# The order of row maxima and scores in a causal attention stage of a two-layer block

## The chip, the cores and the metric

The kernel runs on one NeuronCore of a Trainium2 chip. The metric is the device time of one execution in microseconds (us). Before the change it is 3237.61 us, the median of three runs (3233.86 to 3251.02).

## The reference

The whole program is a two-layer block over `x` of shape 2 x 1024 x 256: a mixture of experts, causal attention, a second attention with a side bias and a convolutional feed-forward, and then a second layer of the same kind. The change lies in the first layer's causal attention, which has 16 heads of 16 columns over 1024 tokens and two batches. Cut to what matters:

```python
q = (y @ Wq) * 16 ** -0.5            # y: 2 x 1024 x 256, split into 16 heads of 16
k, v = split(y @ Wkv)
s = q @ k.T                          # 1024 x 1024 per head and batch
s = where(causal, s, -inf)
p = exp(s - max(s, -1)) / sum(exp(s - max(s, -1)), -1)
out = (p @ v) @ Wo
```

The row maximum has to be known before the exponentials are taken, so the kernel computes the scores twice: once to find the maxima, and once, transposed and with the maximum already subtracted inside the matmul, for the exponentials.

## The kernel before

The attention is done in 8 units `u`: four groups of four heads, two batches each. A unit has 8 blocks `qb` of 128 queries, in a lower half G=0 (blocks 0 to 3) and an upper half G=1 (blocks 4 to 7). The steps of all units stand in one list, made by `attn0_order` (L1206), and every engine walks through that list in `stage_attn0` (L1276) and takes the steps that concern it. The steps are:

- `open` and `max` (L1466 to L1488): one maxima job. TensorE multiplies 128 queries with the keys up to the diagonal (L1482) and adds the causal mask with two small bf16 matmuls (L1485). For the lower half one job holds two heads, for the upper half one head, whose keys take two matmuls. The result goes to one of two slots `m.S` (8 jobs for G=0 and 16 for G=1 in each unit); VectorE reduces it (L1604 for two heads, L1607 for one). A job may start once VectorE is through with the job two slots earlier.
- `turn` (L1489): TensorE transposes the maxima of a half, VectorE cuts them into a high and a low part (L1612, L1614), and SyncE writes both as rows of the query tile (L1379). The scores of that half wait for those rows.
- `scores` (L1494): for a key block `kb` and a head, TensorE computes the transposed scores of the live queries (L1504), with two mask matmuls on the diagonal blocks (L1508). ScalarE takes the exponential (L1547). Three banks turn around.
- `attend` (L1510): four heads' exponentials times the values (L1518), on all 128 rows. One stands behind the scores of the next key block.
- `save`, `den`, `spread`: the sums are copied, inverted and spread, and the output is scaled (L1554, L1526, L1534, L1629).

A segment is what stands between two attends: the four scores of one key block, and the maxima jobs that the order puts among them. G=0 has 4 segments, G=1 has 8. The live queries of a score are 512 columns up to the first diagonal block and then 384, 256 and 128.

Units alternate between rows 0 to 63 and rows 64 to 127 of the array (`rows_of`, L1330): unit `u`'s scores and unit `u + 1`'s maxima, which the order puts beside each other, use different rows. The three code places that set the order are `maxima` (L1211), which lists a half's jobs from the largest query block to the smallest, `score` (L1230), which hands out as many list entries per score as the half's list has for its segments, and `alone` (L1254), which puts jobs where no scores stand, in unit 0 only. A `turn` is put four steps after the last job of its half (`TURN_AFTER`, L1208).

Of the kernel before, what the change touches and what calls it, by code (L numbers as in the profile page):

```python
# [20 lines left out]
QB = S // P  # L21
# [40 lines left out]
def hold(engine, taken):  # L62

    engine.sem_inc(taken, 1)
# [1140 lines left out]

def attn0_order(units):  # L1206

    TURN_AFTER = 4  # L1208
    steps, late, waiting, turns = [], [], None, []

    def maxima(u, G):  # L1211
        jobs = []
        for qb in range(4 * G + 3, 4 * G - 1, -1):
            for first in (range(4) if G else range(0, 4, 2)):
                jobs += [("open", u, qb, first), ("max", u, qb, first)]
        return jobs

    def measure(queue):
        job = queue.pop(0)
        steps.append(job)  # L1220
        if not any(x[1:3] == job[1:3] or x[2] // 4 == job[2] // 4 and x[1] == job[1] for x in queue):
            turns.append([TURN_AFTER, ("turn", job[1], job[2] // 4)])

    def turn_due(all_of_them=False):
        for x in turns:
            x[0] -= 1
        while turns and (all_of_them or turns[0][0] <= 0):
            steps.append(turns.pop(0)[1])

    def score(u, G, queue):  # L1230
        nonlocal late, waiting
        total, given, n = len(queue), 0, (4 * G + 4) * 4
        for kb in range(4 * G + 4):
            for h in range(4):
                steps.append(("scores", u, G, kb, h))
                given += 1
                while queue and (total - len(queue)) * n < total * given:
                    measure(queue)
                turn_due()
            due, late = late, []  # L1240
            for step in due:
                steps.append(step)
                if step[0] == "den":
                    late.append(("spread", step[1]))
            if waiting is not None:
                steps.append(("attend",) + waiting)
                if waiting[2] == 4 * waiting[1] + 3:
                    steps.append(("save", 2 * waiting[0] + waiting[1]))
                    late.append(("den", 2 * waiting[0] + waiting[1]))
            waiting = (u, G, kb)  # L1250
        while queue:
            measure(queue)

    def alone(queue, n):  # L1254
        for _ in range(n):
            measure(queue)

    lower, upper = maxima(0, 0), maxima(0, 1)
    alone(lower, len(lower))
    alone(upper, 4)  # L1260
    turn_due(True)
    alone(upper, 4)
    score(0, 0, upper)
    lower, upper = maxima(1, 0), maxima(1, 1)
    alone(lower, 4)
    turn_due(True)
    alone(lower, 12)
    score(0, 1, upper)
    for u in range(1, units):
        for G in range(2):  # L1270
            score(u, G, maxima(u + 1, G) if u + 1 < units else [])
    last = 2 * units - 1
    return steps + [("attend",) + waiting] + late + [("save", last), ("den", last), ("spread", last)]


def stage_attn0(nc, m, d):  # L1276
# [44 lines left out]
    steps = attn0_order(U)  # L1321
# [19 lines left out]
    with nc.Block() as block:  # L1341
# [88 lines left out]
        def _(pe):  # L1430
# [28 lines left out]
            def slot(step):  # L1459
                k = slot_of[step]  # L1460
                if k >= 2:
                    pe.wait_ge(used, k - 1)
                return m.S[k % 2]

            for step in steps:
                if step[0] in ("open", "max"):  # L1466
                    _, u, qb, first = step
# [1 line left out]
                    half = slice(low_row, low_row + HALF)  # L1469
                    second, L = int(step[0] == "max"), (qb + 1) * P  # L1470
                    if step[0] == "open":
                        if qb == 3 and first == 0:
                            pe.wait_ge(stacked[u % 4], 16 * (9 * (u // 4 + 1) + u // 4))
                        out = slot(("max", u, qb, first))
                    else:
                        out = m.S[slot_of[step] % 2]
                    h = first + second if qb < 4 else first
# [11 lines left out]
                elif step[0] == "turn":  # L1489
                    _, u, G = step  # L1490
# [3 lines left out]
                elif step[0] == "scores":  # L1494
                    _, u, G, kb, h = step
# [14 lines left out]
                elif step[0] == "attend":  # L1510
                    _, u, G, kb = step
# [45 lines left out]
        def _(dve):  # L1557
# [34 lines left out]
            for step in steps:  # L1592
                if step[0] not in ("max", "turn", "den", "spread"):
                    continue
                k = slot_of[step]
                src = m.S[k % 2]
                dve.wait_ge(made, k + 1)
                if step[0] == "max":
                    _, u, qb, first = step
                    L, col = (qb + 1) * P, first * 4 + qb % 4  # L1600
                    if first == 0 and qb % 4 == 3 and u >= 1:
                        dve.wait_ge(made, slot_of[("turn", u - 1, qb // 4)] + 1)
                    if qb < 4:
                        nc.vector.tensor_reduce(mx[0][:, col:col + 5:4], src[:, :].rearrange("p (h n) -> p h n", n=GRP)[:, :, 0:L],  # L1604
                                                AX.X, ALU.max).then_inc(used, 1)
                    else:
                        nc.vector.tensor_reduce(mx[1][:, col:col + 1], src[:, 0:L], AX.X, ALU.max).then_inc(used, 1)  # L1607
                elif step[0] == "turn":
                    _, u, G = step
                    if u >= 1:  # L1610
                        dve.wait_ge(max_rows[G], 32 * u)
                    nc.vector.tensor_scalar(r(m_high[G][:, :]), src[0:16, 0:P], -1.0, None, ALU.mult).then_inc(max_cut, 1)  # L1612
                    dve.wait_ge(max_cut, 2 * (2 * u + G) + 1)
                    nc.vector.scalar_tensor_tensor(r(m_low[G][:, :]), src[0:16, 0:P], -1.0, m_high[G][:, :],  # L1614
                                                   ALU.mult, ALU.subtract).then_inc(max_cut, 1)
                    dve.wait_ge(max_cut, 2 * (2 * u + G) + 2)
                    hold(nc.vector, used)
                elif step[0] == "den":
                    gi = step[1]
                    if gi >= 2:  # L1620
                        dve.wait_ge(widened, gi - 1)
                    nc.vector.reciprocal(rinv[gi % 2][:, :], src[:, 0:16]).then_inc(inverted, 1)
                    dve.wait_ge(inverted, gi + 1)
                    hold(nc.vector, used)
                elif step[0] == "spread":
                    gi = step[1]
                    u, G = divmod(gi, 2)
                    tokens = u % B * S + G * GRP
                    nc.vector.tensor_tensor(OT[:, u // B, tokens:tokens + GRP], OS[gi % 2][:, :], src[:, 0:GRP],  # L1629
                                            ALU.mult).then_inc(normed, 1)  # L1630
                    dve.wait_ge(normed, gi + 1)
                    hold(nc.vector, used)
# [1832 lines left out]
```

## Time and profile before

| what | value |
|---|---|
| median of three runs | 3237.61 us |
| the profiled execution: its own time | 3237.61 us |
| its span | 3235.9 us |
| TensorE busy over the span | 2933.6 us (91%) |
| VectorE busy over the span | 1896.2 us (59%) |
| ScalarE busy over the span | 1575.5 us (49%) |
| maxima and scores of this attention stage | 258 to 632 us from the start |
| there: TensorE, VectorE, ScalarE busy | 350.89, 202.81, 175.94 us |
| there: granted TensorE clock | 0.78 of full |

The profiled execution is the median one of the three. In the tables, PE is TensorE's matmuls, DVE is VectorE, ACT is ScalarE. A matmul's duration in the trace contains its latency, so the distance between two starts, and not the duration, is what one costs in a row. The granted clock is 1.00 (2.4 GHz) or 0.50 (1.2 GHz).

### The profile page before, as it was taken

Reading aid. Unit: us, or ns where it says so; the run is one execution under the profiler, and the core shown is the slowest. Engines: PE = TensorE matmul, PEld = TensorE weight load, DVE = VectorE, ACT = ScalarE, POOL = GpSimd, SP = SyncE. Lnnn points to the kernel's source line nnn. Section 1 sums busy time; section 2 is a strip of 40 time slices with the busy share of each in tenths; the row PEclk is TensorE's granted clock in tenths of the full one; section 3 lists DMA queues with packets and bytes.
Section 4 is the critical chain, followed back from the end, with each engine's and each line's share of the span. In section 5 each row is a group of like instructions: output and inputs, shape, how many; then the busy total and the mean of one; then the engine's idle time right before and its main releaser. Section 6 shows DMA issues by size and latency. Waiting matters only on the chain. (4 is left out here: it accounts for less than half of the span.)

```text
span 3235.9 us, 51056 instructions
## 1 busy us (share of the span) xinstructions
PE 2933.6 (91%) x17691; PEld 2021.5 (62%) x17693; DVE 1896.2 (59%) x4558; ACT 1575.5 (49%) x3849; POOL 377.5 (12%) x728
## 2 busy tenths in 40 slices
PE   7959999999999999848799999988999999959996
PEld 5635555555777778334577777854577777836664
DVE  5455666256777676777577777335677777332223
ACT  4401555435666662654466666233566666213331
POOL 4550000001111110000000000000011111012222
PEclk8976888799999999879899999998999999979998
DMA  4434420045434431004522231005553443341112
GB/s 126 119 105 101 57 42 2 24 153 186 148 116 144 137 104 40 1 20 130 153 79 71 67 86 45 19 2 170 184 156 114 143 142 103 118 158 33 33 33 93
DMA packets 240562, 304.07 MB, mean 94 GB/s; under 512 B 26875, under 2 KB 184699, under 8 KB 240174
## 3 DMA queue, kind: packets, MB, share of 16 engines
q1 hardware_dynamic: 233158, 281.27, 29.5%
q0 software_dynamic: 7152, 19.54, 2.1%
q8 instruction: 146, 2.39, 0.3%
q14 instruction: 106, 0.87, 0.1%
HBM read 227.12 MB, written 73.21 MB: 93 GB/s over the span
## 5 line engine op out<-in xcount | busy, mean ns | idle before, releaser
L2451 ACT ACTIVATE cond_p<-cond_p,cond_negm 128x128 f32<-128x128 f32 (+7 forms) x768 | 593.2, 775 | 408.7 <-DVE cond_negm L2482 407.8
L2432 PE MATMUL ps_o<-cond_pt,cond_v 128*64 128x256 f32 (+1 forms) x3840 | 478.2, 370 | 4.9
L2412 PE MATMUL ps_s<-cond_k_high,cond_q_high 128*128 128x512 f32 (+5 forms) x1152 | 440.8, 388 | 16.2 <-DVE cond_negm L2482 8.0
L2482 DVE CUSTOM_DVE_ANT_0 cond_p<-ps_s,cond_side,cond_null_scores 128x128 f32<-128x128 f32 (+7 forms) x512 | 403.7, 811 | 28.5 <-PE ps_s L2413 23.5
L2413 PE MATMUL ps_s<-cond_k_both,cond_q_both 128*128 128x512 f32 (+5 forms) x1152 | 395.6, 345 | 0.0
L2422 PE MATMUL ps_t<-ident,cond_p 128*128 128x128 f32 x2304 | 348.8, 281 | 6.8 <-ACT cond_pt L2456 4.8
L2432 PEld LDWEIGHTS ps_o<-cond_pt,cond_v 128*64 128x64 f32 x3840 | 237.4, 136 | 180.1 <-issue 89.6
L2422 PEld LDWEIGHTS ps_t<-ident,cond_p 128*128 128x128 f32 x2304 | 249.9, 140 | 105.9 <-issue 77.4
L2412 PEld LDWEIGHTS ps_s<-cond_k_high,cond_q_high 128*128 128x128 f32 x1152 | 221.0, 192 | 38.8 <-DVE cond_negm L2482 21.8
L2490 DVE COPY cond_pt<-ps_t 128x512 f32<-128x512 f32 (+1 forms) x240 | 140.4, 585 | 165.9 <-PE ps_t L2422 164.2
L2456 ACT COPY cond_pt<-ps_t 128x512 f32<-128x512 f32 x384 | 220.0, 573 | 20.2 <-PE ps_t L2422 20.1
L2413 PEld LDWEIGHTS ps_s<-cond_k_both,cond_q_both 128*128 128x128 f32 x1152 | 223.3, 194 | 5.0
L1547 ACT ACTIVATE attn_pt<-ps_t 128x512 f32<-128x512 f32 (+3 forms) x256 | 120.4, 496 | 215.6 <-PE ps_t L1508 140.5
L2482 DVE CUSTOM_DVE_ANT_0 cond_p<-ps_s,cond_toep,cond_null_scores 128x128 f32<-128x128 f32 (+7 forms) x256 | 201.7, 810 | 24.9 <-DMA cond_toep<-distance_bias 12.3
L2390 POOL COPY cond_rb<-cond_rinv 128x256 f32<-128x256 f32 x192 | 76.7, 399 | 1165.4 <-DVE cond_rinv L2508 1165.4
L2490 DVE COPY cond_pt<-ps_o 128x512 f32<-128x512 f32 (+1 forms) x240 | 140.0, 584 | 96.3 <-PE ps_o L2422 96.1
L2422 PE MATMUL ps_o<-ident,cond_p 128*128 128x128 f32 x1152 | 186.0, 277 | 2.4 <-ACT cond_pt L2456 2.4
L1482 PE MATMUL ps_s<-attn_k,attn_q 64*128 64x512 f32 (+3 forms) x384 | 171.5, 496 | 17.5 <-DVE attn_max L1607 8.4
L1607 DVE TENSOR_REDUCE attn_max<-ps_s 128x1 f32<-128x1024 f32 (+3 forms) x128 | 127.3, 1022 | 75.5 <-PE ps_s L1485 75.0
L1120 PE MATMUL ps_s<-cond_wo,attn_out 128*128 128x256 f32 x768 | 167.5, 379 | 0.0
L1120 PEld LDWEIGHTS ps_s<-cond_wo,attn_out 128*128 128x128 f32 x768 | 145.4, 190 | 19.5
L2422 PEld LDWEIGHTS ps_o<-ident,cond_p 128*128 128x128 f32 x1152 | 131.8, 141 | 39.2 <-issue 35.8
(511 smaller groups left out, 4886.6 us busy)
## 6 DMA issues: line engine op xcount, KB each, us to landing
mqa_q_halves<-cond_q_cut SPq DMA_DIRECT2D x96, 512.0 KB, 4.8
cond_q_both<-mqa_q_halves SPq DMA_DIRECT2D x384, 128.0 KB, 3.2
cond_q_high<-mqa_q_halves SPq DMA_DIRECT2D x192, 128.0 KB, 3.0
cond_side<-in_fside_16xSxS SPq DMA_DIRECT2D x32, 512.0 KB, 7.0
moe_experts<-in_L_ffn_W SPq DMA_DIRECT2D x16, 1024.0 KB, 12.2
cond_side<-in_fside_16xSxS SPq DMA_DIRECT2D x32, 448.0 KB, 5.4
cond_side<-in_fside_16xSxS SPq DMA_DIRECT2D x32, 384.0 KB, 5.1
cond_side<-in_fside_16xSxS SPq DMA_DIRECT2D x32, 320.0 KB, 4.6
```

The source lines that it names most:

```text
L1120: last = nc.tensor.matmul(m.SH[t % 4][:, 0:D], proj.heads[:, c, t * P:(t + 1) * P], proj.w[:, c, :], start=(c == 0), stop=(c == n - 1))
L1482: last = nc.tensor.matmul(out[:, at_ + lo:at_ + hi], queries, r(KS[i][half, h, lo:hi]), start=True, stop=not ends)
L1547: nc.scalar.activation(PT[chunk % PTS][:, h, s0:GRP], scores_in[i % TN][:, s0:GRP], ACT.Exp).then_inc(exped, 1)
L1607: nc.vector.tensor_reduce(mx[1][:, col:col + 1], src[:, 0:L], AX.X, ALU.max).then_inc(used, 1)
L2412: nc.tensor.matmul(out, c32(a.Q1[i][:, h, s * P:(s + 1) * P]), c32(a.K1[:, keys]), start=True, stop=False)
L2413: last = nc.tensor.matmul(out, c32(a.Q2[i][:, h, s * P:(s + 1) * P]), c32(a.K2[:, keys]), start=False, stop=True)
L2422: last = nc.tensor.transpose(out[:, r * P:(r + 1) * P], probs(u, r, kb, kb + 1), m.ident[:, :])
L2432: last = nc.tensor.matmul(sums[u % ON][h * HD:(h + 1) * HD, s0 * P:2 * P], a.V[:, b * QB + kb, :], PT[c % PT_SLOTS][:, (2 * h + s0) * P:(h ...
L2451: nc.scalar.activation(p, p, ACT.Exp, bias=negm[u % SMALL][:, r:r + 1], scale=-1.0, accum_out=rsum[u % SMALL][:, r:r + 1]).then_inc(exped, 1)
L2456: nc.scalar.copy(o, i).then_inc(by_act, 1)
L2482: nc.vector.tensor_tensor_reduce(out=probs(u, r, 0, q + 1), in0=m.S[k % 2][:, row_offset(L):row_offset(L) + L], in1=toep_back(u, h, L) if ...
L2490: nc.vector.tensor_copy(o, i).then_inc(by_dve, 1)
```

## The change

`attn0_order` is written anew. Outside it, two conditions name query block 0 in place of 3 as the first of a unit, since the order of the jobs is turned round. The steps themselves, their number and what each computes stay; only their places in the list move.

```diff
-    TURN_AFTER = 4
-    def maxima(u, G):
-        jobs = []
-        for qb in range(4 * G + 3, 4 * G - 1, -1):
-            for first in (range(4) if G else range(0, 4, 2)):
+    def maxima(u):
+        jobs, turn = [], None
+        for qb in range(QB):
+            for first in (range(0, 4, 2) if qb < 4 else range(4)):
                 jobs += [("open", u, qb, first), ("max", u, qb, first)]
-        return jobs
...
-                while queue and (total - len(queue)) * n < total * given:
-                    measure(queue)
-                turn_due()
+                if turn is not None and len(jobs) == turn:
+                    jobs.append(("turn", u, 0))
+            if qb == 3:
+                turn = len(jobs) + 6
+        return jobs + [("turn", u, 1)]
+
+    def share(job):
+        if job[0] == "turn":
+            return 0
+        return job[2] + 1 if job[2] < 4 else 4 if job[0] == "open" else job[2] - 3
...
+    for u in range(units):
+        queue = upper if u == 0 else maxima(u + 1) if u + 1 < units else []
+        given, taken, pace = 0, 0, 1.1 if u else 2.8
         for G in range(2):
-            score(u, G, maxima(u + 1, G) if u + 1 < units else [])
+            if u == 0 and G == 1:
+                steps += queue
+                queue, given, taken, pace = maxima(1), 0, 0, 1.5
+            for kb in range(4 * G + 4):
+                live = min(4, 4 * G + 4 - kb)
+                for h in range(4):
+                    steps.append(("scores", u, G, kb, h))
+                    given += live
+                    while queue and taken < pace * given:
+                        taken += share(queue[0])
+                        steps.append(queue.pop(0))
```

The new order runs through a unit's jobs from the smallest query block to the largest, as one list for both halves. Each job is weighed by its blocks of 128 keys, each score by its live blocks, and jobs are handed out so that their weight keeps to 1.1 times that of the scores. The turn of the lower half stands three jobs of the upper half behind the last lower job; the turn of the upper half stands directly behind that half's last job. For units 1 to 6, whose scores stand beside the next unit's maxima, this gives these jobs per segment:

| segment | G0 kb0 | 1 | 2 | 3 | G1 kb0 | 1 | 2 | 3 | 4 | 5 | 6 | 7 |
|---|---|---|---|---|---|---|---|---|---|---|---|---|
| jobs before | 2 | 2 | 2 | 2 | 2 | 2 | 2 | 2 | 2 | 2 | 2 | 2 |
| their query blocks | 3 | 2 | 1 | 0 | 7 | 7 | 6 | 6 | 5 | 5 | 4 | 4 |
| jobs after | 5 | 2 | 1 | 0 | 4 | 3 | 3 | 2 | 2 | 2 | 0 | 0 |
| their query blocks | 0, 0, 1, 1, 2 | 2, 3 | 3 | - | 4 | 5 | 5, 6, 6 | 6 | 7 | 7 | - | - |

Unit 0 before: its own 8 lower jobs and 4 upper jobs stand ahead of any score (two of the four behind the turn), its other 12 upper jobs stand with its own lower scores, then unit 1's 8 lower jobs stand alone, and unit 1's upper jobs with unit 0's upper scores. After: only its own 8 lower jobs stand alone; its 16 upper jobs stand with its own lower scores, and all 24 jobs of unit 1 stand in the first seven segments of its upper scores (6, 3, 5, 4, 3, 2 and 1).

The next two pieces are from TensorE's queue at the start of unit 2's upper scores. The tiles `attn_k_3628` and `attn_q_3626` hold units 2 and 3 here, each in its half of the rows: unit 2's scores stand under `L1504` (before) or `L1489` (after), and unit 3's maxima under `L1482` or `L1467`. First the order of before, the first segment:

```order
L1504 MATMUL ps_t<-attn_q_3626,attn_k_3628 128x512
L1482 MATMUL ps_s<-attn_k_3628,attn_q_3626 128x512
L1504 MATMUL ps_o<-attn_q_3626,attn_k_3628 128x512
L1482 MATMUL ps_s<-attn_k_3628,attn_q_3626 128x512
L1485 MATMUL ps_s<-attn_mask,attn_unit 128x128 x2
L1504 MATMUL ps_t<-attn_q_3626,attn_k_3628 128x512
L1482 MATMUL ps_s<-attn_k_3628,attn_q_3626 128x512
L1493 MATMUL ps_s<-ident,attn_max_3653 16x128
L1504 MATMUL ps_t<-attn_q_3626,attn_k_3628 128x512
L1482 MATMUL ps_s<-attn_k_3628,attn_q_3626 128x512
L1485 MATMUL ps_s<-attn_mask,attn_unit 128x128 x2
```

Then the same segment's end in the order of after:

```order
L1489 MATMUL ps_o<-attn_q_3626,attn_k_3628 128x512
L1467 MATMUL ps_s<-attn_k_3628,attn_q_3626 128x128
L1470 MATMUL ps_s<-attn_mask,attn_unit 128x128 x2
L1467 MATMUL ps_s<-attn_k_3628,attn_q_3626 128x512
L1489 MATMUL ps_t<-attn_q_3626,attn_k_3628 128x512
L1467 MATMUL ps_s<-attn_k_3628,attn_q_3626 128x128
L1470 MATMUL ps_s<-attn_mask,attn_unit 128x128 x2
L1478 MATMUL ps_s<-ident,attn_max_3653 16x128
L1467 MATMUL ps_s<-attn_k_3628,attn_q_3626 128x512
L1489 MATMUL ps_t<-attn_q_3626,attn_k_3628 128x512
L1467 MATMUL ps_s<-attn_k_3628,attn_q_3626 128x128
L1470 MATMUL ps_s<-attn_mask,attn_unit 128x128 x2
```

Where two jobs (four large matmuls) stood beside four scores, four jobs (eight large matmuls) now stand.

The last segment of the same upper scores, in TensorE's queue of before, with the attends around it:

```order
L1518 MATMUL ps_o<-attn_pt_3630,attn_va 32x384 x4
L1504 MATMUL ps_o<-attn_q_3626,attn_k_3628 128x128
L1508 MATMUL ps_o<-attn_unit,attn_mask 128x128 x2
L1482 MATMUL ps_s<-attn_k_3628,attn_q_3626 128x512
L1504 MATMUL ps_t<-attn_q_3626,attn_k_3628 128x128
L1508 MATMUL ps_t<-attn_unit,attn_mask 128x128 x2
L1482 MATMUL ps_s<-attn_k_3628,attn_q_3626 128x128
L1485 MATMUL ps_s<-attn_mask,attn_unit 128x128 x2
L1504 MATMUL ps_t<-attn_q_3626,attn_k_3628 128x128
L1508 MATMUL ps_t<-attn_unit,attn_mask 128x128 x2
```

And in that of after:

```order
L1503 MATMUL ps_o<-attn_pt_3630,attn_va 32x384 x4
L1489 MATMUL ps_o<-attn_q_3626,attn_k_3628 128x128
L1493 MATMUL ps_o<-attn_unit,attn_mask 128x128 x2
L1489 MATMUL ps_t<-attn_q_3626,attn_k_3628 128x128
L1493 MATMUL ps_t<-attn_unit,attn_mask 128x128 x2
L1489 MATMUL ps_t<-attn_q_3626,attn_k_3628 128x128
L1493 MATMUL ps_t<-attn_unit,attn_mask 128x128 x2
L1489 MATMUL ps_o<-attn_q_3626,attn_k_3628 128x128
L1493 MATMUL ps_o<-attn_unit,attn_mask 128x128 x2
L1503 MATMUL ps_o<-attn_pt_3631,attn_va 32x256 x4
```

The maxima matmuls have left this segment; only the unit's own scores stand between the two attends.

## Rows read from the trace of the kernel before

**Rows 1.** The page: the span.

```profile
span 3235.9 us, 51056 instructions
```

**Rows 2.** Busy time by stretch: stretch, length, busy us (instructions) per engine, clock, DMA.

```profile
258.00:632.00 374.00, 350.89 (x2759) 199.91 (x2759) 202.81 (x256) 175.94 (x400) 9.19 (x15) 0.78 0.23 34
...
469.60:506.30 36.70, 33.44 (x348) 18.93 (x346) 25.08 (x33) 21.48 (x51) 1.23 (x2) 1.00 0.32 47
506.30:546.30 40.00, 37.39 (x348) 21.48 (x347) 25.53 (x33) 21.77 (x52) 1.23 (x2) 0.87 0.01 2
...
604.00:628.00 24.00, 24.00 (x97) 10.32 (x94) 0.69 (x1) 10.13 (x21) 0.13 (x1) 0.50 0.00 1
```

**Rows 3.** Waits of PE's matmuls from 258 to 632 us: total, times, longest.

```profile
PE ps_s L1482 <- DVE attn_max L1607: 8.4, 8, 1.2
PE ps_s L1482 <- DVE attn_max L1604: 7.4, 9, 1.0
```

**Rows 4.** The timeline of PE at full clock: start, length, engine, line, operation.

```profile
335.77 0.50 PE L1482 MATMUL ps_s<-attn_k,attn_q 64*128 64x512 f32 x1
...
336.47 0.50 PE L1482 MATMUL ps_s<-attn_k,attn_q 64*128 64x512 f32 x1
...
338.40 0.38 PE L1504 MATMUL ps_t<-attn_q,attn_k 64*128 64x256 f32 x1
338.41 0.50 PE L1482 MATMUL ps_s<-attn_k,attn_q 64*128 64x512 f32 x1
338.63 0.28 PE L1508 MATMUL ps_t<-attn_unit,attn_mask 64*128 64x128 bf16 x2
338.72 0.36 PE L1504 MATMUL ps_o<-attn_q,attn_k 64*128 64x256 f32 x1
...
339.00 0.50 PE L1482 MATMUL ps_s<-attn_k,attn_q 64*128 64x512 f32 x1
...
339.83 0.85 PE L1518 MATMUL ps_o<-attn_pt,attn_va 128*32 128x384 f32 x8
...
355.32 0.50 PE L1504 MATMUL ps_t<-attn_q,attn_k 64*128 64x512 f32 x1
...
355.66 0.39 PE L1504 MATMUL ps_o<-attn_q,attn_k 64*128 64x512 f32 x1
```

**Rows 5.** The timeline of PE at half clock, the stage's first jobs and first score.

```profile
263.05 0.66 PE L1482 MATMUL ps_s<-attn_k,attn_q 64*128 64x384 f32 x1
...
263.71 0.56 PE L1482 MATMUL ps_s<-attn_k,attn_q 64*128 64x256 f32 x1
...
264.27 0.56 PE L1482 MATMUL ps_s<-attn_k,attn_q 64*128 64x256 f32 x1
...
266.14 0.45 PE L1482 MATMUL ps_s<-attn_k,attn_q 64*128 64x128 f32 x1
...
266.60 0.45 PE L1482 MATMUL ps_s<-attn_k,attn_q 64*128 64x128 f32 x1
...
268.09 1.20 PE L1482 MATMUL ps_s<-attn_k,attn_q 64*128 64x512 f32 x2
...
269.29 1.20 PE L1482 MATMUL ps_s<-attn_k,attn_q 64*128 64x512 f32 x2
...
270.84 0.38 PE L1493 MATMUL ps_s<-ident,attn_max 128*16 128x128 f32 x1
...
275.84 0.79 PE L1504 MATMUL ps_t<-attn_q,attn_k 64*128 64x512 f32 x1 [1.14 <-DMA attn_q<-attn_max_low]
```

**Rows 6.** VectorE's groups by shape: count, busy us, mean ns, idle before.

```profile
L1607 DVE TENSOR_REDUCE attn_max<-ps_s 128x1 f32<-128x1024 f32 x32 | 38.7, 1224 | 13.0 <-PE ps_s L1485 12.4
...
L1607 DVE TENSOR_REDUCE attn_max<-ps_s 128x1 f32<-128x640 f32 x32 | 25.1, 821 | 12.7 <-PE ps_s L1485 12.7
```

**Rows 7.** Busy time by stretches of 4 us: ahead of the clock's first and last fall between units.

```profile
356.00:360.00 4.00, 2.78 (x21) 1.25 (x19) 2.58 (x4) 2.21 (x5) 0.00 (x0) 0.76 1.05 127
...
560.00:564.00 4.00, 2.78 (x21) 1.40 (x21) 1.94 (x4) 1.79 (x4) 0.00 (x0) 0.86 0.02 4
```

More of the change, by code:

```diff
@@ L1206, in attn0_order @@
 def attn0_order(units):
-    TURN_AFTER = 4
-    steps, late, waiting, turns = [], [], None, []
-    def maxima(u, G):
-        jobs = []
-        for qb in range(4 * G + 3, 4 * G - 1, -1):
-            for first in (range(4) if G else range(0, 4, 2)):
-                jobs += [("open", u, qb, first), ("max", u, qb, first)]
-        return jobs
[L1218 to L1236, printed above, removed]
-                while queue and (total - len(queue)) * n < total * given:
-                    measure(queue)
-                turn_due()
[L1240 to L1269, printed above, removed]
-        for G in range(2):
-            score(u, G, maxima(u + 1, G) if u + 1 < units else [])
+    area = QB * (QB + 1) // 2
@@ new lines, in attn0_order @@
+    steps, late, waiting = [], [], None
+    def maxima(u):
+        jobs, turn = [], None
+        for qb in range(QB):
+            for first in (range(0, 4, 2) if qb < 4 else range(4)):
+                jobs += [("open", u, qb, first), ("max", u, qb, first)]
+                if turn is not None and len(jobs) == turn:
[7 more added lines that the diff above has]
+        return job[2] + 1 if job[2] < 4 else 4 if job[0] == "open" else job[2] - 3
@@ new lines, in attn0_order @@
+    first_unit = maxima(0)
+    upper = [job for job in first_unit if job[:3] == ("turn", 0, 1) or (job[0] != "turn" and job[2] >= 4)]
+    steps += [job for job in first_unit if job not in upper]
+    for u in range(units):
+        queue = upper if u == 0 else maxima(u + 1) if u + 1 < units else []
+        given, taken, pace = 0, 0, 1.1 if u else 2.8
+        for G in range(2):
+            if u == 0 and G == 1:
[9 more added lines that the diff above has]
+                        steps.append(queue.pop(0))
+                due, late = late, []
+                for step in due:
+                    steps.append(step)
+                    if step[0] == "den":
+                        late.append(("spread", step[1]))
+                if waiting is not None:
+                    steps.append(("attend",) + waiting)
+                    if waiting[2] == 4 * waiting[1] + 3:
+                        steps.append(("save", 2 * waiting[0] + waiting[1]))
+                        late.append(("den", 2 * waiting[0] + waiting[1]))
+                waiting = (u, G, kb)
+        steps += queue
@@ L1471, in _ @@
                     if step[0] == "open":
-                        if qb == 3 and first == 0:
+                        if qb == 0 and first == 0:
                             pe.wait_ge(stacked[u % 4], 16 * (9 * (u // 4 + 1) + u // 4))
@@ L1600, in _ @@
                     L, col = (qb + 1) * P, first * 4 + qb % 4
-                    if first == 0 and qb % 4 == 3 and u >= 1:
+                    if first == 0 and qb % 4 == 0 and u >= 1:
                         dve.wait_ge(made, slot_of[("turn", u - 1, qb // 4)] + 1)
```

## The prediction

> **What bounds the kernel now.** I first read the page for the span [rows 1]. The change touches one stage, so the next view is the table of stretches. The stage takes 374 us, TensorE is busy for 350.89 of them at a mean granted clock of 0.78, and VectorE for 202.81 [rows 2]. TensorE sets the end here. The table of waits has only 8.4 + 7.4 = 15.8 us in which its maxima matmuls wait for VectorE [rows 3]. One unit at full clock, from 469.6 to 506.3, takes 36.7 us with VectorE busy for 25.08; the next has some half clock (0.87) and takes 40.0 with the same work [rows 2].
>
> Then I read TensorE's timeline. At 338.40 a score of one unit starts and at 338.41 a maxima matmul of the next: the two halves of the array's rows work at the same time [rows 4]. Up to the attend at 339.83 four scores take 4 x 0.32 us (338.40 to 338.72 is one) and two jobs 2 x 0.59 (338.41 to 339.00). One after the other they would be 2.5 us; the segment took 1.43. So a segment's TensorE time is the longer of two lists, its scores and its maxima jobs, and then the attend closes it, since that needs all rows. The sum turns on how evenly the two lists match.
>
> In the order of that view the maxima matmul of 338.41 stands behind that score's masks, which start at 338.63, and behind the next score, which starts at 338.72. The Trainium skill, "TensorE: Matmul & The Clock Gate", section "Step-by-step: what each phase is for", says that matmuls stay in program order and only weight loads are drawn forward; this trace does not agree. By that rule two scores and one job in turn would take (0.32 + 0.59) x 2 = 1.84 us here, where 1.43 were taken. It is a rival below.
>
> **What one item costs.** Half clock [rows 5]: a head with its mask takes 0.66 us at 384 columns, 0.56 at 256 and 0.46 at 128, so 0.10 a block and 0.76 at 512. An upper job takes 1.20 at 1024 (268.09 to 269.29), and with 0.107 less a block 1.09, 0.98 and 0.87 for 896, 768 and 640. A plain score of 512 is at most 0.57, nearly half a job of 1024 (two such matmuls and a mask); the jobs are longer in nearly every such segment, so its size hardly counts. Full clock [rows 4]: a diagonal score takes 0.32 at 256, and with 0.05 a block 0.43, 0.38 and 0.27 at 512, 384 and 128; a plain one 0.34 (355.32 to 355.66); an upper job 0.59 at 640, 0.70 at 768 (335.77 to 336.47), and with 0.05 a block 0.75 and 0.80. A lower job is two heads, twice the diagonal score.
>
> **A middle unit at half clock.** Before, the lower half's jobs match the scores exactly (two jobs of two heads beside four scores of that size): 3.04 + 2.64 + 2.24 + 1.84 = 9.8 us. After, its first segment has jobs 0, 0, 1, 1, 2: 2 x 0.92 + 2 x 1.12 + 1.32 = 5.40 against scores of 3.04; the second has 1.32 + 1.52 = 2.84; then 2.24 and 1.84. Sum 12.3, so 2.5 more. Upper half before: 2.40, 2.40, 2.28, 2.28 (plain scores, 4 x 0.57), 3.04, 2.64, 2.24, 1.84 = 19.1. After: 4 x 0.87 = 3.48, 3 x 0.98 = 2.94, 0.98 + 2 x 1.09 = 3.16, 2.28, 3.04, 2.64, 2.24, 1.84 = 21.6. Another 2.5, together 5.0 us.
>
> **The same at full clock.** Lower: 5.6 before; after, 2 x 0.54 + 2 x 0.64 + 0.76 = 3.12, then 0.76 + 0.86 = 1.62, 1.28 and 1.08, so 7.1: 1.5 more. Upper: 1.60, 1.60, 1.50, 1.50, 1.72, 1.52, 1.28, 1.18 = 11.9 before; after 2.36, 2.10, 2.20, 1.50, 1.72, 1.60, 1.28, 1.08 = 13.8: 1.9 more. Together 3.4 us. Here VectorE is close behind: four reductions of 0.821 [rows 6] are 3.3 us in the segment whose jobs take TensorE 2.36, and in the last two upper segments and the last lower one VectorE has no job. It can't use those, since a job fills one of two slots and is not made ahead. TensorE now waits 15.8 us / 8 = 2.0 a unit for it [rows 3]; I take 1 us more, between none (the longer TensorE lists hide it) and 3 (all the excess of VectorE in two segments).
>
> **The turn.** The upper turn now stands directly behind the job whose maximum it needs. TensorE's queue stops for that reduction, 1.22 us for 1024 columns [rows 6], and the scores behind it stop with it: 1.2 us a unit, nothing if the other rows are still busy. Before, four steps stood between. What the earlier turn brings, rows that arrive before the scores, is worth little: the one wait for a row in the steady part is absent from the waits, and the stage's first is 1.14 us [rows 5]. The DMAs, two per turn, are the same number; SyncE's loads stand behind them as before.
>
> A middle unit so costs 5.0 + 1.2 = 6.2 us at half and 3.4 + 1.2 + 1.0 = 5.6 at full clock. Six units (1 to 6; 7 has no jobs beside it) make 36 us.
>
> **Unit 0** runs at half clock. Before, unit 1's lower jobs stand alone, 9.8 us, and its upper jobs with scores, 19.1: 28.9. After, the seven segments have 6.7, 3.9, 4.6, 4.1, 3.4, 2.6 and 2.2 us and the last 1.8: 29.3. Ahead of the first score, the row of maxima takes 275.84 - 270.84 = 5.0 us from the turn, and before, two upper jobs of 1.2 us fill 2.4 of them [rows 5]; now nothing stands there, and they are done later: 2.4 us, and the turn waits as above for 1.2 twice. I take 6 us for unit 0, between 0 and 10.
>
> **The clock.** A fall costs (40.0 - 36.7) = 3.3 us in a unit [rows 2]. Before there are seven falls between units; the first and the last come in stretches where TensorE was busy for 2.78 of 4 us [rows 7]. Unit 7 shows more: with its scores alone and no maxima beside them, TensorE is busy for 24.00 of 24.00 us and the clock is 0.50 throughout [rows 2]. The new order makes such a piece in each unit, where the upper scores end with no jobs, and more waits for VectorE besides. I take one more fall in each of six units, 20 us; none gives 0. The far end: 3.3 us were lost for 0.26 x 40.0 = 10.4 us of half clock; the stage's 0.78 means 0.44 x 374 = 165 us of it, and with the other 209 us at half as well 209 x 3.3/10.4 = 66 more are lost. A gain is possible too: all seven falls gone is -23.
>
> **Sum.** 36 + 6 + 20 = 62 us on the profiled execution's own 3237.61, which is also the median of the three shown: 3300 us. Nothing outside the stage is moved; it starts 62 us later.
>
> **Rivals.**
> - Only the lists cost, and the clock falls as often as now: 42 us, 3280. For it: the falls are not fully explained by waits. Against it: unit 7.
> - The lists cost nothing, since VectorE paces a full-clock unit anyway, and TensorE's lists only fill waits that it has: 0 to 12 us, 3243. For it: 25.08 us of VectorE in 36.7. Against it: the mismatch is the same for both engines, as the heavy segments are heavy for VectorE too.
> - Faster: work is handed out by its weight, TensorE's 15.8 us of waits go, unit 1's jobs stand no longer alone, and with the waits the falls go: -16 - 23 = -39, 3199. It decides if the waits come from the segments with the longest reductions. Against it: those hold two jobs now, and the new order puts three to five in one segment.
> - Matmuls start strictly in program order, as the page has it. Then a job hides one score, and the finer mixing would hide some 0.3 us more in each of 12 segments x 6 units: -22, 3216. Against it: 1.43 us where it asks 1.84.
> - The change does not do what it says: excluded by the rows of the order, which show four jobs for two.
>
> **How the numbers follow.** Forecast (lists and clock, 3285 to 3340): 0.56. Lists alone: 0.28. Covered by VectorE: 0.08. Faster by waits and clock: 0.06. Program order: 0.02. A change within 0.5% (16 us) can't be told from none by a measurement of this kernel. Faster 0.08, same 0.08, slower 0.84. The range leaves out the two faster cases, most of the covered one, and the clock's far end: the low end is lists of 24 us (TensorE's present waits of 16 us swallow part of the 42), 3260; the high end is 42 and three more falls in each of the six units, 60, which is near that far end: 3340.
>
> **What would show it.** In the profile after, the stage from 258 us should end near 694 in place of 632, with TensorE's waits for VectorE at 25 to 45 us. The first upper segment's maxima matmuls should run on alone for over 1 us after the fourth score. A middle unit at full clock should take 42 us, and the granted clock of the stage should be under 0.78. A transpose of maxima should wait about 1.2 us for a reduction. The prediction is wrong if a middle unit at full clock takes under 38 us (the lists don't count), or if the clock stays full through the segments without jobs (then 3280).

## The result, and the profile after

The changed kernel takes 3320.4 us (median of four runs, 3315.51 to 3326.61) where the kernel before takes 3238.82 in the same comparison: a ratio of 1.0247, 95% interval 1.0212 to 1.0282, so 2.5% or some 81 us slower. The profiled execution is the quickest seen of the changed kernel, 3301.45 us with a span of 3299.7, which is 64 us over the span of before [rows 1]. Both differences are used below: the profiles for where the time lies, the timed runs for what a change is worth. They are not the same: the profile shows three quarters of the 81 us.

The page of the changed kernel, and its table of stretches (stretch, length, busy us and instructions of PE, PEld (TensorE's weight loads), DVE, ACT, POOL (GpSimd), then the granted clock and DMA):

```profile
span 3299.7 us, 51058 instructions
PE 2979.9 (90%) x17693; PEld 2046.2 (62%) x17693; DVE 1895.4 (57%) x4558; ACT 1580.8 (48%) x3849; POOL 380.3 (12%) x728
...
258.00:694.00 436.00, 394.21 (x2750) 222.27 (x2749) 200.94 (x253) 181.32 (x400) 9.69 (x16) 0.73 0.19 28
419.90:467.70 47.80, 43.01 (x348) 24.40 (x348) 25.20 (x32) 22.41 (x50) 1.23 (x2) 0.82 0.24 35
466.30:483.40 17.10, 15.96 (x78) 8.50 (x76) 7.74 (x9) 5.89 (x11) 0.62 (x1) 0.50 0.01 2
...
490.00:494.00 4.00, 2.54 (x28) 1.19 (x24) 2.91 (x4) 1.64 (x4) 0.00 (x0) 1.00 0.02 4
...
493.90:497.80 3.90, 3.90 (x44) 2.46 (x40) 0.00 (x0) 2.41 (x8) 0.00 (x0) 1.00 0.04 11
...
510.00:514.00 4.00, 2.83 (x28) 1.57 (x28) 2.84 (x5) 1.96 (x4) 0.00 (x0) 1.00 0.18 23
514.00:518.00 4.00, 3.91 (x27) 2.25 (x24) 2.55 (x3) 2.83 (x5) 0.00 (x0) 0.51 0.02 4
...
658.41:690.63 32.22, 32.15 (x136) 14.82 (x136) 0.94 (x2) 13.83 (x29) 0.62 (x1) 0.50 0.00 1
```

Nearly all of the 64 us lies in this stage, and VectorE's total is the same (1895.4 against 1896.2 us), as no work was added. From its first matmul to its last scaled output the stage takes 439.1 us (256.3 to 695.4) where before took 376.7 (258.9 to 635.6): 62 us more, and it ends 60 us later. Its clock falls from 0.78 [rows 2] to 0.73. A middle unit (419.9 to 467.7, from one copy of the lower half's sums to the next unit's) takes 47.8 us, with VectorE busy for the same 25 us as in the 36.7 and 40.0 us of before. Four such stretches in a row, from 419.9 to 611.1, take 47.8 us each; the two ahead of them take 53.2 and 53.0. Once in each of the four begins a stretch of 17.1 us at half clock, always at the same place: at 466.3, 514.0, 561.8 and 609.6, which are 47.8 us apart.

Between the units there are seven falls of the clock, as many as before. But together they last some 113 us (0.82 over the 314 us from 333 to 647), where before they lasted some 71 (0.87 over the 273 us from 331 to 604).

The waits of PE's matmuls for VectorE (total, times, longest), in the changed kernel:

```profile
PE ps_s L1467 <- DVE attn_max L1592: 19.6, 30, 1.1
PE ps_s L1478 <- DVE attn_max L1592: 9.8, 8, 1.5
PE ps_t L1489 <- DMA attn_q<-attn_max_low: 5.7, 2, 4.7
```

The maxima matmuls' wait for the single-head reductions has gone from 8.4 us [rows 3] to 19.6. There is a new one, 9.8 us of the transpose (L1478) for the reduction in front of it, and the first score's wait for the row of maxima has gone from 1.1 us to 4.7.

The timeline of PE in the crowded first upper segment (here unit 3's scores under L1489 and unit 4's maxima under L1467):

```profile
462.64 0.50 PE L1489 MATMUL ps_t<-attn_q,attn_k 64*128 64x512 f32 x1
462.65 0.32 PE L1467 MATMUL ps_s<-attn_k,attn_q 64*128 64x128 f32 x1
...
464.11 0.50 PE L1467 MATMUL ps_s<-attn_k,attn_q 64*128 64x512 f32 x1 [0.54 <-DVE attn_max L1592]
464.11 0.50 PE L1489 MATMUL ps_t<-attn_q,attn_k 64*128 64x512 f32 x1
...
464.84 0.28 PE L1478 MATMUL ps_s<-ident,attn_max 128*16 128x128 f32 x1
465.70 0.49 PE L1467 MATMUL ps_s<-attn_k,attn_q 64*128 64x512 f32 x1 [0.59 <-DVE attn_max L1592]
465.71 0.50 PE L1489 MATMUL ps_t<-attn_q,attn_k 64*128 64x512 f32 x1
...
466.98 0.66 PE L1503 MATMUL ps_o<-attn_pt,attn_va 128*32 128x128 f32 x8
```

From the first score to the attend at 466.98 are 4.3 us, at full clock nearly to the end, for scores that need 4 x 0.34. And it shows something that the prediction had not seen: the score of 464.11 starts with the job of 464.11. It stands behind that job in the queue, and while the job waits for its slot the scores wait too. So a crowded segment is not only the longer of two lists; it makes both lists wait for VectorE. The clock falls at its end, at 466.3 here and at 514.0 in the next unit, where TensorE was busy for 2.83 of the 4 us ahead of the fall.

Two of the stretches above speak against simple rules for the clock. From 490 to 494 TensorE was busy for still less, 2.54 of 4 us, as the early transpose waited there for its reduction, and the clock stayed at 1.00. And from 493.9 to 497.8 stand the upper segments without jobs (VectorE's busy time is 0.00): the clock stayed at 1.00 in them too, and equally at 446, 542 and 589 us in the units around. The prediction had named this as a sign that it is wrong.

### The profile page after: what moved, and what is told of

Same layout as the page of the kernel before. It is cut to its first block and busy times, and to the rows that moved or that the text cites. A ratio compares the mean times of both kernels' runs of the same rounds, so it can differ in the third digit from the quotient of the medians.

```text
span 3299.7 us, 51058 instructions
## 1 busy us (share of the span) xinstructions
PE 2979.9 (90%) x17693; PEld 2046.2 (62%) x17693; DVE 1895.4 (57%) x4558; ACT 1580.8 (48%) x3849; POOL 380.3 (12%) x728
## 5 line engine op out<-in xcount | busy, mean ns | idle before, releaser
L1467 PE MATMUL ps_s<-attn_k,attn_q 64*128 64x512 f32 (+3 forms) x384 | 175.3, 508 | 23.3 <-DVE attn_max L1592 19.6
L1592 DVE TENSOR_REDUCE attn_max<-ps_s 128x1 f32<-128x640 f32 (+3 forms) x128 | 128.2, 1022 | 91.8 <-PE ps_s L1470 90.6
L1120 PEld LDWEIGHTS ps_s<-cond_wo,attn_out 128*128 128x128 f32 x768 | 145.4, 190 | 19.5
```

Source lines behind the costliest of these rows:

```text
L1120: last = nc.tensor.matmul(m.SH[t % 4][:, 0:D], proj.heads[:, c, t * P:(t + 1) * P], proj.w[:, c, :], start=(c == 0), stop=(c == n - 1))
L1467: last = nc.tensor.matmul(out[:, at_ + lo:at_ + hi], queries, r(KS[i][half, h, lo:hi]), start=True, stop=not ends)
```

## The experiments

All times are medians, and each ratio is to the kernel before, run on the same chip in the same comparison. The kernel before itself moves by a few us between comparisons (3238.82 to 3247.55), so kernels of different comparisons are compared by their ratios; 0.1% is 3.2 us. A difference of two ratios has the uncertainty of both: it stands below as "45 us, give or take 17". In the new kernels the two conditions on a half's first job ask for the first job of the list, whatever it is.

### The turn a little later

```diff
 # the order of after, then for units 1 to 7
+            turn = steps.pop(place)
+            ... # put four scores further on
+            steps.insert(ahead, turn)
```

> The order of after, with one thing put back: the turn of the upper half stands four scores behind its last job (units 1 to 7), as it did before the change. Theory of the prediction (lists, one turn wait, clock): the wait of the transpose, measured at 9.8 us in all in the profile of after, goes, so 7 to 12 us less than after, some 3310 us; the granted clock hardly moves. Rival (the wait at the turn is also what brings the clock down, since TensorE stands in a place where the rest of the unit is thin): the half-clock stretches between units shrink too, and 30 to 45 us come back, some 3280 us. If neither: same as after, 3320 us.

3274.72 us, 1.0105 (1.0065 to 1.0146). Against 1.0247 this gives back 1.4%, 45 us give or take 17, and the rival has it: moving seven small transposes by four scores returns about half of the loss. A middle unit of its profile, and the half-clock stretch inside it:

```profile
450.30:494.70 44.40, 40.76 (x348) 23.10 (x348) 25.06 (x33) 22.17 (x51) 1.23 (x2) 0.88 0.25 38
467.10:477.30 10.20, 10.20 (x47) 5.15 (x47) 4.04 (x5) 2.17 (x4) 0.61 (x1) 0.50 0.01 2
```

The unit takes 44.4 us for 47.8, and its half-clock stretch 10.2 for 17.1. At 3.3 us lost per 10.4 of half clock (the prediction's figure), 6.9 us less of it are, by this estimate, 2.2 us, and the remaining 1.2 us are the size of the wait itself. Seven units so make 24 us, close to the 20 between the two profiled executions (3299.7 and 3279.6). The timed runs differ by 45. A part of the rest may be what the next run shows, that some executions hold the half clock much longer; no profile of a slower execution of the changed kernel was taken.

### Which units carry it

```diff
+    start = ("scores", 1, 0, 0, 0)
+    head, tail = a[:a.index(start)], b[b.index(start):]   # unit 0 from one order, the rest from the other
```

> Unit 0 (and all of unit 1's maxima) in the order of before, everything from unit 1's scores on in the order of after. Prediction's sum: 56 of the 62 us (36 of lists, 20 of clock) sit in units 1 to 6 and 6 us in unit 0, so 72 to 76 of the 81.6 us measured stay, some 3311 us. Rival (the start of the stage carries half of the loss, as its half-clock stretch grew from 68 to 75 us): 3280 us.

3316.17 us, 1.0222 (1.0174 to 1.0271): nearly all of the loss, as the prediction's sum had it. From its profile, the longest half-clock stretch, the unit that it begins in, and another unit:

```profile
539.90:584.30 44.40, 42.49 (x256) 26.00 (x250) 15.00 (x22) 15.93 (x36) 1.23 (x2) 0.50 0.01 2
514.10:574.40 60.30, 56.40 (x348) 32.45 (x348) 25.51 (x32) 23.25 (x50) 1.23 (x2) 0.58 0.01 2
...
413.24:466.29 53.05, 48.45 (x348) 27.76 (x348) 25.27 (x33) 22.80 (x50) 1.23 (x2) 0.73 0.22 32
```

One unit here takes 60.3 us, since the clock stays at half for 44.4 us on end. The other full units of this profile take 55.2, 53.1, 47.8 and 52.3, so the same work in the same order does not take the same time in every unit. That the order varies more from one execution to the next is likely but not shown: four timed runs spread over 27 us here, thirteen of the kernel before over 23.

> The other half: unit 0 (and all of unit 1's maxima) in the order of after, units from 1 on in the order of before. Prediction's sum: 6 to 10 us over before, 3245 to 3249 us. Rival (the start carries half of the loss): some 3280 us.

3240.26 us, 1.0006 (0.998 to 1.0033): 2 us, anything between -7 and 11, so the runs can't tell the 6 us of the prediction from none. The profile shows them: from the first matmul to the copy of unit 1's lower sums are 107.2 us (255.0 to 362.2), where before has 100.9 (258.9 to 359.8). The first score waits 5.26 us for its row of maxima in it, as foreseen. The stage also starts 3.9 us earlier in this profile, and its later units have other half-clock stretches, and so the whole comes out even.

### Filling the segments without jobs

```diff
+            if (G, kb) in ((1, 6), (1, 7)) and h in (0, 2) or (G, kb) == (0, 3) and h == 1:
+                steps.append(("pad", u + 1, n))
```

> The order of after, and in the segments of units 1 to 6 in which it puts no maxima jobs (lower key block 3, upper 6 and 7) five extra products of keys with keys on the other rows, each as large as a job of 640 keys; VectorE only reads 8 columns of each. They are additional work whose results nobody uses. Theory that segments without jobs bring the clock down (the prediction's 20 us): TensorE has as much beside the scores there as before, the falls go, 15 to 25 us faster than after, some 3300 us, granted clock up. Rival (the falls come from the waits in the crowded segments and at the turn, not from the thin ones): no change against after, or up to 10 us slower for the added slots, 3320 to 3330 us.

3319.5 us, 1.0259 (1.0179 to 1.0339), no change against after, though the interval is wide (26 us either way). The half-clock stretch is there as in after, to the tenth:

```profile
412.50:429.60 17.10, 15.96 (x76) 8.50 (x77) 7.74 (x9) 5.99 (x12) 0.61 (x1) 0.50 0.00 1
461.60:509.60 48.00, 43.17 (x358) 24.71 (x359) 26.05 (x37) 22.42 (x51) 1.23 (x2) 0.82 0.24 35
```

So the prediction's reason for the clock, that the segments without jobs bring it down, is refuted for these units: filled, they change nothing, and unfilled they ran at full clock in the profile of after. The extra products fit in for 0.2 us a unit. One unit of this profile (557.4 to 617.8) takes 60.4 us at 0.58, so the long half clock of the run above is no single case.

### The early turn in the order of before

```diff
+        steps.remove(("turn", u, 1))
+        last = max(i for i, s in enumerate(steps) if s[0] == "max" and s[1] == u and s[2] >= 4)
+        steps.insert(last + 1, ("turn", u, 1))
```

> The order of before, with one thing of the change: the upper turn of units 1 to 7 stands directly behind its last job. In the order of after, putting that turn four scores later gave back 45 us. If the turn's place costs by itself: 7 x 1.2 us of waits for the reduction and more by the clock, 20 to 40 us over before, 3260 to 3280 us. Rival (it costs only together with the ascending blocks and the job-less segments: here the last job has 640 keys, its reduction takes 0.82 and not 1.22 us, and the segment it stands in ends there anyway): 0 to 8 us, 3240 to 3248 us.

3226.67 us, 0.9942 (0.9921 to 0.9964): faster than before, which neither theory had. The transpose waits for the reduction here too. The waits in this profile:

```profile
PE ps_s L1508 <- DVE attn_max L1622: 8.4, 7, 1.2
PE ps_s L1497 <- DVE attn_max L1622: 8.4, 8, 1.2
```

Seven waits of 1.2 us, 8.4 in all, and still 17 us less. In its profile the clock stands at half for some 138 us of the stage (0.81 over 362.7 us), 27 less than before, which at the prediction's 3.3 us per 10.4 is an estimated 9 of the 11 us by which the stage is shorter:

```profile
397.21:434.17 36.96, 33.41 (x348) 18.99 (x348) 25.42 (x33) 21.47 (x51) 1.23 (x2) 0.98 0.30 46
...
549.88:596.33 46.45, 45.03 (x290) 25.08 (x290) 16.61 (x21) 22.58 (x51) 1.23 (x2) 0.65 0.01 2
596.33:619.47 23.14, 22.86 (x136) 10.96 (x136) 0.94 (x2) 12.91 (x29) 0.62 (x1) 0.77 0.00 1
```

It is not less in every unit: the first line was 43.7 us before and the second 35.9. The last line is unit 7's upper scores from the copy of its lower sums on, the same 136 matmuls that took 30.2 us at 0.56 before and 32.2 at 0.50 in after. Nothing in them was changed; what differs is when and at which clock the kernel comes to them. By its own length the price of a wait on TensorE can't be read here.

### Two jobs a segment, blocks ascending

```diff
-        for qb in range(4 * G + 3, 4 * G - 1, -1):
+        for qb in range(4 * G, 4 * G + 4):
```

> The order of before, two jobs for each segment and turns four steps late, but in every half the query blocks ascend, as after. It takes the sizes of the change and leaves its handing-out by weight. If the ascending blocks are part of the loss: slower than before. By the lists at full clock the lower half is 0.43 x 4 + 0.38 x 4 + 2 x 0.76 + 2 x 0.86 = 6.5 us for 5.6, the upper 4 x 1.36 + 1.72 + 1.52 + 1.60 + 1.60 = 11.9 with jobs of 1.18 and 1.40 under scores of 1.36, for 11.9, but the long reductions (1.22 us) now stand beside the longest segments: between 8 us slower and 25 us faster, 3215 to 3248 us. I expect faster, some 3220.

3220.07 us, 0.9936 (0.9913 to 0.9959). One of the things that the change did to the list, turning the blocks round, is by itself a gain of 0.6%. A unit of its profile, one at full clock, and unit 7's upper scores, which alone are 7 us shorter than before:

```profile
426.90:465.30 38.40, 36.49 (x348) 21.09 (x348) 24.95 (x33) 21.51 (x51) 1.23 (x2) 0.91 0.30 45
...
352.54:388.47 35.93, 34.01 (x348) 19.42 (x348) 25.00 (x33) 21.49 (x51) 1.23 (x2) 1.00 0.32 46
579.86:603.30 23.44, 23.15 (x136) 11.11 (x136) 0.95 (x2) 12.92 (x30) 0.62 (x1) 0.76 0.00 1
```

With that, the way from before to after splits into three steps: 0.9936 for the blocks, from there 1.7% (55 us, give or take 15) up to 1.0105, and 1.4% (45 us, give or take 17) for the place of the upper turn. The middle step is the handing-out by weight with all that came with it: one list for both halves, the place of the lower turn, and unit 0.

### The early turn with ascending blocks

The same edit as two sections above, on the run with ascending blocks.

> The run with ascending blocks (3220 us), and the upper turn of units 1 to 7 directly behind its last job. In the order of before, whose last upper job has 640 keys, the early turn brought 17 us; in the order of after it cost 45. If what counts is the job in front of the turn (1024 keys, 1.22 us of reduction, TensorE's queue stopped for it) : 8 to 30 us over the run with ascending blocks, 3228 to 3250 us. Rival (it costs only where the segments behind it have no jobs, as in the order of after): no change or faster, 3205 to 3222 us.

3255.5 us, 1.0042 (1.0015 to 1.0068): 1.1%, 34 us give or take 11, over the ascending blocks with the late turn. With two jobs in every segment and none without, the early turn costs about as much as in the order of after, so it needs no thin segment behind it. Its profile has the wait and the clock:

```profile
PE ps_s L1508 <- DVE attn_max L1622: 10.6, 7, 1.5
...
432.40:475.80 43.40, 40.47 (x348) 23.71 (x348) 25.19 (x32) 22.45 (x50) 1.23 (x2) 0.81 0.26 37
```

The wait is 1.5 us in place of 1.2, as the reduction in front has 1024 keys [rows 6] in place of 640. Seven times 0.3 us explain nothing of a difference between -17 and +34 us. What differs is the clock: between the units it is 0.74 to 0.86 here. Over the whole stage it stands at half for some 84 us more than with the late turn (0.74 over 388.2 us, against 0.83 over 346.6), by the same estimate 27 of the 42 us by which the two profiles' stages differ. Why the early turn lowers the clock here and not in the order of before is not shown.

### The handing-out by weight, half by half

```diff
+        elif s[0] == "max" and s[2] // 4 == HALF_NEW:      # 0: lower, 1: upper
+            taken.setdefault(at, []).extend([("open",) + s[1:], s])
```

Both start from the run with ascending blocks and the late turn. A job's two matmuls stand together here, where in the order of after other steps can stand between them.

> The run with ascending blocks (3220 us), and for units 3 to 7 and the lower half of unit 2 the lower jobs handed out by weight as in the order of after (5, 2, 1 and 0 in the four segments), turns late. By the lists of the prediction the lower half is 1.5 us a unit at full and 2.5 at half clock over an even order of descending blocks, and ascending blocks have half of that already: 6 units, 4 to 10 us, 3224 to 3230 us. Rival (the segment without jobs brings the clock down): 3235 to 3245.

3223.31 us, 0.994 (0.9915 to 0.9965): against 0.9936 nothing, give or take 11 us.

> The same with the upper jobs instead (4, 3, 3, 2, 2, 2, 0, 0), turns late. Lists: 1.9 us a unit at full and 2.5 at half clock over even ones, and 1 us for VectorE; 6 units, 12 to 20 us, and with the clock as often down as in the run with the late turn 25 to 45 us: 3232 to 3265 us. With the run before it the two should add up to the 55 us between ascending blocks and the order of after with the late turn (3275); if they don't, the two parts help each other.

3233.07 us, 0.9966 (0.9947 to 0.9986): 0.3%, 10 us give or take 10. One unit of each, the lower first:

```profile
428.80:466.30 37.50, 36.15 (x352) 21.11 (x348) 25.10 (x33) 21.63 (x51) 1.23 (x2) 0.95 0.30 44
...
431.00:468.60 37.60, 35.99 (x348) 21.33 (x350) 24.71 (x33) 21.58 (x50) 1.23 (x2) 1.00 0.32 45
```

At full clock the upper list costs what the sum had: 37.6 us a unit against 35.9 with even segments, 1.7 where 1.9 were said. The half clock is nearly gone from the middle units in both runs (3.5 us a unit with the lower jobs by weight, none with the upper), though a unit still has two segments without jobs in the second and one in the first.

Nothing and 10 us do not add up to the 55 us of both. With both, and the late turn, a unit takes 44.4 us, of which 10.2 at half; taking 3.3 us off for the half clock leaves 41.1. So the two together cost 3.5 us a unit beyond either. What may stand behind it: a crowded lower segment next to a crowded upper one; a job's first matmul that stands in the queue ahead of a score and waits for its slot, which these two runs avoid; the place of the lower turn; unit 0. These were not told apart.

### More work for unit 7

```diff
+        if s[0] == "scores" and s[1] == units - 1 and s[4] in (1, 3):
+            steps.append(("pad", units - 2, n))
```

> The order of before, and beside the scores of unit 7, which have no maxima jobs, 24 extra products of keys with keys on the other rows (as in the run with extra products, their results are not used). It asks whether unit 7, busy throughout at half clock (24.00 of 24.00 us), is slow for want of work on the other rows. If so, the clock rises there and the stage ends 5 to 15 us earlier though it has more to do: 3225 to 3235 us. If not: 3240 to 3250.

3226.0 us, 0.9936 (0.9915 to 0.9957): 24 added products make the kernel 0.6% faster. The profiled execution is the slowest of the four and no faster than before as a whole; in it unit 7's upper scores, from the copy on, take 20.8 us for the 30.2 of before. A stretch of them, which had 0.50 throughout before [rows 2]:

```profile
607.00:621.00 14.00, 13.78 (x128) 7.20 (x127) 2.53 (x12) 9.45 (x23) 0.00 (x0) 1.00 0.00 1
```

### A written table, and both together

```diff
+JOB_BLOCKS = [1, 4, 0, 2, 4, 3, 2, 0, 3, 7, 1, 4, 5, 5, 5, 4, 7, 6, 6, 6, 7, 5, 7, 6]
+JOBS_AFTER = [0, 1, 0, 1, 1, 0, 0, 1, 0, 1, 0, 1, 0, 1, 0, 1, ...]   # for each of 48 scores
+TURNS_AFTER = {0: 32, 1: 50}
```

> Unit 0 as before; from unit 1 on a written table that mixes lower and upper blocks, hands out at most three jobs a segment and at least one in every segment, and puts the turns over four scores behind their last job. If the loss is the crowding of the lists and the wait at the turn, an order with the lists evened over all segments should beat before: 3200 to 3225 us. If only the count of jobs beside each score counts, which is nearly that of before: 3240.

3218.8 us, 0.9913 (0.9886 to 0.9939).

> The written table (3219 us) and the extra products beside unit 7's scores (which gave 17 us on the order of before). If the two gains are separate places of the stage: 3200 to 3212 us, the best of all. Rival (the table's stretch of half clock at the end is already part of its gain): 3215 to 3220.

3201.38 us, 0.9857 (0.9808 to 0.9906): 1.4% under the kernel before and 3.8% under the changed one, the fastest of all and as foreseen. Against the table alone it is 0.6%, give or take as much, and the profiles place it: their stages differ by 10 us, all of it at the end (the whole spans by 16). Only the extra products are unused; the outputs are the same. First a middle unit and unit 7's last part, then the same part with the table alone:

```profile
425.20:460.70 35.50, 34.97 (x348) 20.89 (x349) 24.90 (x33) 21.54 (x52) 1.23 (x2) 1.00 0.31 46
566.80:586.30 19.50, 18.55 (x164) 9.70 (x160) 3.28 (x16) 12.81 (x30) 0.62 (x1) 1.00 0.00 1
```

```profile
566.60:596.40 29.80, 29.27 (x136) 13.12 (x134) 0.94 (x2) 13.76 (x30) 0.61 (x1) 0.57 0.00 1
```

The same end of the stage takes 19.5 us with 28 matmuls more (x164 for x136), and 29.8 without. Everything ahead of unit 7's scores is the same in both.

## Why the prediction was right, and where it was not

The direction, the range and the place were right: 3320.4 lies in 3260 to 3340, and of the 60 us by which the last copy of sums comes later in the profiles (690.6 against 630.7), 51 lie between the copies of units 1 and 7. A middle unit without its half clock takes an estimated 47.8 - 17.1 x 3.3/10.4 = 42.4 us, where 42 was forecast, and a transpose waits 1.2 us. The stage takes 62 us more, and its clock is 0.73. The split came out too: some 65 us more at half clock are worth an estimated 21 us, where 20 were said, and some 42 remain for the lists and waits, as said. The size, 62 us, is that of the profiled execution (64), which was the quickest of five, and short of the timed runs (81). That the parts sum so well is in part luck, as the steps behind them missed as follows.

**The lists.** The step "the longer of two lists" missed what the queue does: a job that waits for its slot holds the scores behind it, as the pair at 464.11 shows. The first upper segment, 2.36 us in the sum, took 4.3. By themselves the two halves' lists cost 0 and 10 us over six units, each give or take 10, and 55 together with what else differs. The upper list's 1.9 us a unit at full clock were sized well (1.7 measured); that the costs of the two halves add was not.

**The size of the blocks.** The prediction gave ascending blocks no term of their own; by its sum the upper half is even with descending ones (11.9 us both). They brought 20 us.

**The turn.** Its wait was sized well (1.2 us a unit said, 9.8 us over eight measured), but it was counted as a wait only. Its place cost 45 us here and 34 with even segments, and brought 17 in the order of before, by the estimates above mostly through more or less time at half clock. This is the term that was mis-sized most: 8 us said (7 waits of 1.2), 45 measured by the timed runs and 20 by the profiles.

**The clock.** The amount was right for the profiled execution and the reason wrong. The prediction took one more fall in each of six units, in the segments without jobs, by the example of unit 7. The number of falls stayed at seven and they grew longer; the segments without jobs ran at full clock in units 2 to 6, and filling them changed nothing. That was the prediction's own sign that this step is wrong; the 3280 us that it joined to the sign did not follow, as the clock fell elsewhere. The fall comes at the end of the crowded first upper segment, with TensorE waiting in it; that the crowding causes it is not shown, as a stretch with more waiting (490 to 494) had no fall. Nor is unit 7 slow for want of jobs alone: its last 136 matmuls ran at 0.50 to 0.57 in some orders and at 0.75 to 0.77 in others. Products beside them did raise the clock.

**Unit 0.** 6 us said, 2 measured with an interval that holds the 6, and 6.3 in the profile's first 107 us.

**Two slips in the working.** Two scores and one job in turn are (0.32 + 0.59) x 2 = 1.82 us, not 1.84. And the maxima matmul of 338.41 stands behind the score's masks (338.63) but ahead of the next score (338.72), not behind it: the order of a segment is score, masks, first matmul of the job, next score. The start ahead of the masks is enough for the reading that matmuls pass others in the queue.

The rival by strict program order foresaw 22 us less and was rightly given little: the kernel is 81 us slower, and the masks of 338.63 were passed. The faster rival failed as said: the waits grew, from 15.8 to some 32 us with the transposes'.

The Trainium skill, "TensorE: Matmul & The Clock Gate", section "Why this matters for your kernels", asks for TensorE to be kept busy without gaps so that it runs at full clock. For the middle units the traces agree in part: the fall at 514.0 comes behind a stretch with gaps (2.83 us busy of 4), but none comes behind one with more (2.54 of 4). For unit 7 they do not: it was busy for 24.00 of 24.00 us at half clock [rows 2], and ran at full clock when products on the other rows stood beside its scores.

## What to carry to other kernels

Where TensorE's clock moves between its two levels inside a stage, the price of an order can't be summed from waits: read from the trace where the clock falls, and what ran ahead of it, and then try the order; seven transposes moved by four scores were worth 45 us, give or take 17. Beside work on one half of the array's rows, spread the other half's work evenly: all the orders with two jobs in each segment and the late turn were faster than the one that bunched them. That no job which may wait for a buffer should stand ahead of work that could run is what the pair at 464.11 suggests; no run tried it alone. Where a last stretch has only half the rows in use and runs at half clock, even useless products on the other rows can pay.

## What the runs showed of the hardware

- Matmuls on rows 0 to 63 and 64 to 127 start within 10 ns of each other (338.40 and 338.41), and a matmul can start ahead of others that stand before it in the queue on the other rows (338.41 against the masks at 338.63). A wait for a semaphore in the queue also holds what stands behind it on the other rows (both at 464.11, after 0.54 us in which TensorE was idle).
- Unit 7's upper scores, the same 136 matmuls: 32.2 us at 0.50, 30.2 at 0.56, 23.1 at 0.77, with other orders of the work ahead of them; 19.5 us at 1.00 with 28 matmuls added on the other rows.
- The half clock can come back at the same place of each unit: four units of 47.8 us in a row with 17.1 us at half clock in each. The profiles of two other kernels with nearly the same order each had a unit of 60 us at 0.58, in one of them with the half clock held for 44.4 us on end.
- The same early transpose was a gain of 17 us in one order and a loss of 34 and 45 in two others, with waits of 1.2 to 1.5 us in all three.
